# A batch normalization between two graph layers: ScalarE's square root and a fifth of the normalizing ahead of the weight copies, the weight folding behind the column sums, and the stores of h cut by partitions over two queues

## The chip, the cores and the metric

The kernel runs on one core of a Trainium2 chip, as one launch. The metric is device microseconds from start to end. The engines that matter here are TensorE (PE), VectorE (DVE), ScalarE (ACT), GpSimd (POOL) and SyncE (SP, which only issues DMAs). Each runs its own instructions in order; semaphores order them against each other. DMAs are carried out by 16 DMA engines, which all issuing engines share.

## The reference, cut to what matters

Two graph layers work on 3125 nodes of 256 features and 50,000 edges. Between them lies the part that the change touches: x after the first layer is normalized per row, cut at zero, and then normalized per column over all nodes.

```python
h = jnp.maximum(_layernorm(x, axis=-1), 0.0)
x = x + _L0_gnn_ref(h, ..., src, dst)              # graph attention, two layers
h = jnp.maximum(_layernorm(x, axis=-1), 0.0)
# _L1_gnn_ref begins:
mean = jnp.mean(feat, axis=0)
var = jnp.var(feat, axis=0)
h = (feat - mean) * jax.lax.rsqrt(var + EPS) * gamma + beta
feat_in = h @ W_in + b_in
feat_out = h @ W_out + b_out
a_in = jax.ops.segment_sum(feat_in[src] * iw[:, None], dst, num_segments=N)
a_out = jax.ops.segment_sum(feat_out[dst] * ow[:, None], src, num_segments=N)
xi = jnp.concatenate((a_in, a_out), axis=1) @ W_x2i + b_x2i
hh = h @ W_h2h                                      # then the gates of a GRU cell
```

## The kernel before, in words

The 3125 rows are held as 25 tiles of 125 rows, one row to a partition: `x_sb` is 125 partitions x 25 tiles x 256 columns. The kernel is a chain of stages. Each is one or more blocks; all engines meet at a barrier at its end, and GpSimd then clears the stage's semaphores (`end_stage`). Nothing of a stage begins before every engine and every awaited DMA of the one before is done.

The stage at issue lies between the aggregation of the first graph network (`ag2`) and that of the second (`ag3`). In it run side by side:

- GpSimd: four small memsets, then `send_back("bk3", ...)`: two halves of 28 indirect DMAs each, 56 in all. Each (line 1423) scatters 128 words of 4 bytes into `back` in HBM. `ag3` reads `back`. At its end GpSimd waits until all have landed (line 1433). It waits for no other engine after the memsets.
- SyncE: eleven loads (weights `w_io`, `w_x`, `w_h`, biases, gamma and beta), then five stores of the finished h (line 1624). Each store takes one part of five tiles: 125 partitions x 5 x 256 f32 values to `h_tab`, in pieces of 1 KB. SyncE waits for all five to land.
- VectorE: x = x + attention output / its sum (line 1679, 25 tiles); `row_stats` (mean and variance of each row, lines 629 to 642), in which ScalarE takes the square root (line 650); the normalizing of 25 tiles into `hb`, in five parts of five (line 1695); then, for the column statistics, subtracting the column mean (line 1702), and last the scaling and shifting of each part (lines 1712, 1713).
- ScalarE, in this order: two copies `w_t` (line 1662), five copies `wf` and `b_f` (lines 1666, 1667) for which it waits on TensorE's folding, then the square root of `row_stats` (line 650), then ReLU in place on each part (line 1720), squares into the memory of `acc` (line 1723), and the square root of the column variance (line 1725).
- TensorE, in this order: eight transposes of `w_io` (line 1644), the weight folding W_in x W_x2i and W_out x W_x2i and of the biases (lines 1651 to 1656), then two passes of column sums, 25 matmuls against a matrix of ones each (line 1733): over h, and over the squares.

The order on each engine is the order in which the blocks and lines are written: code of a later block on an engine stands behind all of its code of an earlier one. An f32 matmul or its weight load appears in the trace as two records. The folded weights `wf` and `b_f` are first read in `ag3`.

Of the kernel before, what the change touches and what calls it, by code (L numbers as in the profile page):

```python
# [5 lines left out]
ALU, ACT, AX = mybir.AluOpType, mybir.ActivationFunctionType, mybir.AxisListType  # L6
# [3 lines left out]
TN = 125  # L10
# [108 lines left out]
def build(nc, x, src, dst, edge_weight, edge_weight_n2, W1, a1, W2, a2, gamma, beta,  # L119
          W_in, b_in, W_out, b_out, W_x2i, b_x2i, W_h2h, out):  # L120
    ctx = ExitStack()
    with ctx:
# [1471 lines left out]
        with ExitStack() as scope:  # L1594
# [5 lines left out]
            third = sb("third", [1, 3], F32, scope)  # L1600
            with nc.Block() as block:
                @block.sync
                def _(sp):
# [18 lines left out]
                    for i in range(PARTS):  # L1622
                        sp.wait_ge(s_n, 2 * PARTS + i + 1)
                        sp.dma_start(h_tab[i * PT * TN:(i + 1) * PT * TN, :].rearrange("(t p) d -> p t d", p=TN),
                                     hb3[:, i * PT:(i + 1) * PT, 0:D]).then_inc(s_h, 16)
                    sp.wait_ge(s_h, 16 * PARTS)
# [11 lines left out]
                def _(pe):  # L1638
# [8 lines left out]
                    pe.wait_ge(s_fold, 4)  # L1647
                    for i in range(2):
                        for k in range(KD):
                            for m in range(KD):  # L1650
                                nc.tensor.matmul(bank[4 + 2 * i + k][:], w_t[:, i, (m * KD + k) * 128:(m * KD + k + 1) * 128],
                                                 w_x[:, 2 * i + m, :], start=(m == 0), stop=(m == KD - 1))
                    for i in range(2):
                        for m in range(KD):
                            nc.tensor.matmul(bank[2][0:3, :], b_cols[:, i, m, :], w_x[:, 2 * i + m, :], start=(i + m == 0), stop=False)
                    nc.tensor.matmul(bank[2][0:3, :], third[:], b_x[:], start=False, stop=True).then_inc(s_fold, 1)

                @block.scalar
                def _(act):
# [3 lines left out]
                    act.wait_ge(s_fold, 5)  # L1663
                    for i in range(2):
                        for k in range(KD):
                            nc.scalar.activation(wf[:, i, k, :], bank[4 + 2 * i + k][:], ACT.Copy)
                    nc.scalar.activation(b_f[:], bank[2][0:3, :], ACT.Copy)
# [14 lines left out]
                row_stats(block, "st2")  # L1682

                @block.vector
                def _(dve):
# [6 lines left out]
                    with dve.Fori(0, PARTS) as i:  # L1692
                        for k in range(PT):
# [22 lines left out]
                def _(act):  # L1716
                    for i in range(PARTS):
                        o = hb3[:, i * PT:(i + 1) * PT, 0:D]
# [257 lines left out]
```

## Time and profile before

| what | value |
|---|---|
| time, median of 3 runs | 2564.75 us (2563.12 to 2565.99) |
| the profiled execution, its own time | 2575.25 us |
| its span, first to last instruction | 2572.8 us |
| PE busy | 1896.3 us, 74% |
| DVE busy | 1564.3 us, 61% |
| ACT busy | 484.1 us, 19% |
| POOL busy | 1664.2 us, 65% |
| mean granted clock of TensorE | 0.745 of full speed |
| this stage in the span | from about 1727.9 us to 1838.3 us |

The shares are averages over many stages. For one stage the page is read only to find it; what counts is the timeline of each engine between two barriers. Times in the timelines are microseconds from the start of the span. "SPq" and "DVEq" are the queues (sequencers) of those engines: a DMA row on SPq shows how long the issuing took, not the transfer.

### The profile page before, as it was taken

Reading aid. Unit: us, or ns where it says so; the run is one execution under the profiler, and the core shown is the slowest. Engines: PE = TensorE matmul, PEld = TensorE weight load, DVE = VectorE, ACT = ScalarE, POOL = GpSimd, SP = SyncE. Lnnn points to the kernel's source line nnn. Section 1 sums busy time; section 2 is a strip of 40 time slices with the busy share of each in tenths; the row PEclk is TensorE's granted clock in tenths of the full one; section 3 lists DMA queues with packets and bytes.
Section 4 is the critical chain, followed back from the end, with each engine's and each line's share of the span. In section 5 each row is a group of like instructions: output and inputs, shape, how many; then the busy total and the mean of one; then the engine's idle time right before and its main releaser. Section 6 shows DMA issues by size and latency. Waiting matters only on the chain. (4 is left out here: it accounts for less than half of the span.)

```text
span 2572.8 us, 44175 instructions
## 1 busy us (share of the span) xinstructions
PE 1896.3 (74%) x9034; PEld 1222.4 (48%) x9035; DVE 1564.3 (61%) x5065; ACT 484.1 (19%) x1904; POOL 1664.2 (65%) x1762
## 2 busy tenths in 40 slices
PE   3674772666766765551889997876199999999985
PEld 2334661444444443551333333334177777777752
DVE  6467996777777775773555555555344444444456
ACT  2200002555555554000000000002000000100024
POOL 4307776777777767766777777767465656656532
PEclk9755555778777788555555556557599999999999
DMA  8997860333333331971333333330455555555423
GB/s 233 302 329 163 161 126 23 106 105 106 105 106 106 105 94 51 245 180 31 105 105 105 105 104 105 105 117 5 153 172 180 187 159 184 165 179 190 158 88 114
DMA packets 154182, 351.25 MB, mean 137 GB/s; under 512 B 40017, under 2 KB 60681, under 8 KB 150784
## 3 DMA queue, kind: packets, MB, share of 16 engines
q1 hardware_dynamic: 77392, 180.84, 24.1%
q0 software_dynamic: 73536, 166.29, 22.8%
q10 hardware_dynamic: 3154, 3.20, 0.6%
q14 instruction: 87, 0.71, 0.1%
q8 instruction: 13, 0.21, 0.0%
HBM read 283.37 MB, written 66.82 MB: 136 GB/s over the span
## 5 line engine op out<-in xcount | busy, mean ns | idle before, releaser
L1023 POOL DMA_INDIRECT ag_rowb<-z_tab,ag_ixb x832 | 789.9, 949 | 269.1 <-issue 223.8
L1133 DVE TENSOR_TENSOR acc<-acc,bank 125x261 f32 (+2 forms) x1248 | 526.7, 422 | 547.9 <-PE bank L1167 506.0
L1167 PE MATMUL bank<-ag_rowb,ag_selb 128*125 128x257 f32 (+1 forms) x1664 | 699.4, 519 | 162.1 <-DMA ag_rowb<-h_tab,ag_ixb 57.8
L1167 PEld LDWEIGHTS bank<-ag_rowb,ag_selb 128*125 128x125 f32 x1664 | 344.8, 238 | 511.3 <-DVE ag_selb L1113 283.6
L1023 POOL DMA_INDIRECT ag_rowb<-h_tab,ag_ixb x416 | 394.3, 948 | 236.4 <-PE bank L1167 123.9
L1423 POOL DMA_INDIRECT back<-stage_bw,stage_bp x392 | 402.7, 1027 | 134.0 <-issue 122.4
L1823 PE MATMUL bank<-hb,base_block 125*125 125x257 f32 (+1 forms) x1450 | 373.1, 380 | 0.0
L1171 PE MATMUL bank<-ag_scl,ag_selb 128*125 128x261 f32 x832 | 293.0, 505 | 55.9 <-ACT ag_scl L1043 23.1
L1823 PEld LDWEIGHTS bank<-hb,base_block 125*125 125x125 f32 (+1 forms) x1450 | 271.6, 187 | 44.4
L1171 PEld LDWEIGHTS bank<-ag_scl,ag_selb 128*125 128x125 f32 x832 | 192.8, 249 | 136.6 <-DVE ag_selb L1116 65.4
L874 PE MATMUL bank<-s_part,es_sel_o 125*128 125x100 bf16 (+1 forms) x2496 | 155.7, 234 | 138.1 <-DVE es_sel_o L852 50.8
L1043 ACT ACTIVATE ag_scl<-ag_rowb,w_all 128x64 f32<-128x64 f32 x832 | 237.8, 333 | 0.0
L1326 PE MATMUL bank<-key_part,ident_b 98*128 98x512 bf16 x297 | 125.4, 557 | 141.9 <-DVE match L1339 110.5
L1035 ACT ACTIVATE ag_ixb<-dst_index 128x8 int32 (+1 forms) x156 | 31.0, 204 | 967.8 <-PE bank L1167 870.0
L874 PEld LDWEIGHTS bank<-s_part,es_sel_o 125*128 125x128 bf16 x2496 | 139.4, 124 | 147.3 <-issue 94.0
L1113 DVE TENSOR_SCALAR ag_selb<-col,dst_local,dst_weight 128x125 f32<-128x125 f32 x416 | 156.0, 376 | 36.9 <-PE bank L1167 34.9
L1113 DVE TENSOR_SCALAR ag_selb<-col,dst_local,w_all 128x125 f32<-128x125 f32 x416 | 148.9, 358 | 35.7 <-PE bank L1167 35.4
L1116 DVE TENSOR_SCALAR ag_selb<-col,dst_local 128x125 f32<-128x125 f32 x416 | 123.8, 298 | 59.8 <-PE bank L1171 46.3
L1120 DVE TENSOR_TENSOR ag_scl<-ag_rowb,w_all 128x128 f32<-128x128 f32 x416 | 119.4, 287 | 27.5 <-DMA ag_rowb<-z_tab,ag_ixb 24.0
L1339 DVE SCALAR_TENSOR_TENSOR match<-bank,key_col,upto 128x128 bf16<-128x128 f32 x392 | 125.0, 345 | 13.9 <-PE bank L1332 11.9
L1041 ACT ACTIVATE ag_scl<-w_all 128x5 f32 (+1 forms) x416 | 85.7, 206 | 218.1 <-DMA ag_rowb<-z_tab,ag_ixb 176.3
L1326 PEld LDWEIGHTS bank<-key_part,ident_b 98*128 (+1 forms) x297 | 26.3, 116 | 189.9 <-issue 164.7
(310 smaller groups left out, 1632.2 us busy)
## 6 DMA issues: line engine op xcount, KB each, us to landing
back<-zero SPq DMA_DIRECT2D x25, 1812.5 KB, 26.4
base_block<-back SPq DMA_DIRECT2D x25, 1812.5 KB, 8.4
es_rows_l<-row_local SPq DMA_DIRECT2D x104, 256.0 KB
es_rows_o<-row_other SPq DMA_DIRECT2D x104, 256.0 KB
ag_rowb<-z_tab,ag_ixb POOLq DMA_INDIRECT x832, 2.8
ag_rowb<-h_tab,ag_ixb POOLq DMA_INDIRECT x416, 4.0
back<-stage_bw,stage_bp POOLq DMA_INDIRECT x392
gate_tab<-base_res SPq DMA_DIRECT2D x25, 250.0 KB
```

Of the source, the lines that this page charges most:

```text
L874: nc.tensor.matmul(o, sel_o[0:TN, b, k * CH:(k + 1) * CH], s_part[:, m, 0:H * NT], start=(m == 0), stop=(m == 2))
L1023: nc.gpsimd.indirect_dma_start(rows[:, k % RB, 0:D], None, table, bass.IndirectOffsetOnAxis(ap=ix[:, k:k + 1], axis=0)).then_inc(s_rows[k ...
L1043: last = nc.scalar.activation(scaled[:, k % RING, h * HID:(h + 1) * HID], rows[:, k, h * HID:(h + 1) * HID], ACT.Copy, scale=w_all[:, bass ...
L1113: nc.vector.tensor_scalar(o, col[:, 0:TN], it["local"][:, bass.ds(n, 1)], weight[:, bass.ds(n, 1)], ALU.is_equal, ALU.mult).then_inc(s_sel, 1)
L1116: nc.vector.tensor_scalar(o, col[:, 0:TN], it["local"][:, bass.ds(n, 1)], None, ALU.is_equal).then_inc(s_sel, 1)
L1133: nc.vector.tensor_tensor(o, o, bank[k % BANKS][0:TN, 0:W], ALU.add).then_inc(s_added, 1)
L1167: nc.tensor.matmul(o[:, 0:W], sel[:, k % RING, :], rows[:, k, 0:W], start=True, stop=True).then_inc(s_product, 1)
L1171: nc.tensor.matmul(o[:, 0:W], sel[:, k % RING, :], scaled[:, k % RING, :], start=True, stop=True).then_inc(s_product, 1)
L1326: last = nc.tensor.matmul(bank[4 + b][:], ident_b[0:BP, bass.ds(s + self.first, 1)].to_broadcast([BP, 128]), key_part[:, m, :], start=(m = ...
L1339: return nc.vector.scalar_tensor_tensor(match[:, b, k, :], bank[4 + b][:, k * CH:(k + 1) * CH], key_col[:, bass.ds(j, 1)], upto[:], ALU.is ...
L1423: nc.gpsimd.indirect_dma_start(back, bass.IndirectOffsetOnAxis(ap=stage_bp[:, h, k:k + 1], axis=0), stage_bw[:, h, k:k + 1], None).then_in ...
L1823: last = nc.tensor.matmul(bank[4][0:TN, 0:HW], self.block_in[0:high, b, t * TN:(t + 1) * TN], hb[0:high, t * HW:(t + 1) * HW], start=(t == ...
```

## The change

Five things change.

1. The folding matmuls move from ahead of both column sums to behind them on TensorE; the eight transposes stay in front.
2. ScalarE's copies `wf` and `b_f` move to the end of its program in the stage. Only the two `w_t` copies stay ahead of the square root.
3. `row_stats` is called with a semaphore `s_ln`, and so also computes `shift` = -mean x rstd and signals that it is done (lines 643 to 645).
4. VectorE normalizes four tiles of each part instead of five. ScalarE does the fifth straight from `x_flat`, with ReLU, scale and bias in one instruction, and its in-place ReLU then covers four tiles.
5. Each store of a part is cut by partitions into 0 to 64 (SyncE's queue), 64 to 112 and 112 to 125 (ScalarE's queue). SyncE waits for all fifteen. ScalarE's folding copies stand behind its ten stores.

```diff
+            def store_part(eng, i, lo, hi):
+                eng.dma_start(h_tab[i * PT * TN:(i + 1) * PT * TN, :].rearrange("(t p) d -> p t d", p=TN)[lo:hi],
+                              hb3[lo:hi, i * PT:(i + 1) * PT, 0:D]).then_inc(s_h, 16)
...
                         sp.wait_ge(s_n, 2 * PARTS + i + 1)
-                        sp.dma_start(h_tab[i * PT * TN:(i + 1) * PT * TN, :].rearrange("(t p) d -> p t d", p=TN),
-                                     hb3[:, i * PT:(i + 1) * PT, 0:D]).then_inc(s_h, 16)
-                    sp.wait_ge(s_h, 16 * PARTS)
+                        store_part(sp, i, 0, 64)
+                    sp.wait_ge(s_h, 16 * 3 * PARTS)
...
-                row_stats(block, "st2")
+                s_ln = sem("bn_ln")
+                row_stats(block, "st2", s_ln)
...
                     with dve.Fori(0, PARTS) as i:
-                        for k in range(PT):
+                        for k in range(PT - 1):
...
                 def _(act):
+                    act.wait_ge(s_ln, 1)
                     for i in range(PARTS):
-                        o = hb3[:, i * PT:(i + 1) * PT, 0:D]
+                        t = (i + 1) * PT - 1
+                        nc.scalar.activation(hb3[:, t, 0:D], x_flat[:, t * D:(t + 1) * D], ACT.Relu, scale=rstd[:, t:t + 1], bias=shift[:, t:t + 1])
+                        o = hb3[:, i * PT:t, 0:D]
                         act.wait_ge(s_n, i + 1)
                         nc.scalar.activation(o, o, ACT.Relu).then_inc(s_a, 1)
...
                     nc.scalar.activation(vec[:, 3, :], vec[:, 3, :], ACT.Sqrt, bias=eps[0:TN, :]).then_inc(s_q, 1)
+                    for i in range(PARTS):
+                        act.wait_ge(s_n, 2 * PARTS + i + 1)
+                        for lo, hi in ((64, 112), (112, TN)):
+                            store_part(nc.scalar, i, lo, hi)
+                    act.wait_ge(s_fold, 5)
+                    for i in range(2):
+                        for k in range(KD):
+                            nc.scalar.activation(wf[:, i, k, :], bank[4 + 2 * i + k][:], ACT.Copy)
+                    nc.scalar.activation(b_f[:], bank[2][0:3, :], ACT.Copy)
```

The same folding lines stand unchanged in TensorE's program, behind the column sums.

How TensorE's program of the stage stands before the change (`w_io`, `w_t` are weights, `hb` is h, `acc` holds the squares):

```order
L1644 MATMUL bank<-ident,w_io 128x128 x8
L1651 MATMUL bank<-w_x,w_t 128x512 x8
L1655 MATMUL bank<-w_x,b_cols 3x512 x4
L1656 MATMUL bank<-b_x,third 3x512
L1727 UNCONDITIONAL_BRANCH
L1733 MATMUL bank<-hb,ones 125x256 x25
L1733 MATMUL bank<-acc,ones 125x256 x25
```

The same place with the change:

```order
L1648 MATMUL bank<-ident,w_io 128x128 x8
L1729 UNCONDITIONAL_BRANCH
L1735 MATMUL bank<-hb,ones 125x256 x25
L1735 MATMUL bank<-acc,ones 125x256 x25
L1741 MATMUL bank<-w_x,w_t 128x512 x8
L1745 MATMUL bank<-w_x,b_cols 3x512 x4
L1746 MATMUL bank<-b_x,third 3x512
```

The thirteen folding matmuls have moved from ahead of the fifty column-sum matmuls to behind them.

ScalarE's program from the stage's start, before the change:

```order
L1662 ACTIVATE w_t<-bank 128x512 x2
L1666 ACTIVATE wf<-bank 128x512 x4
L1667 ACTIVATE b_f<-bank 3x512
L647 UNCONDITIONAL_BRANCH
L650 ACT_TABLE_LOAD
L650 ACTIVATE rstd<-rstd,eps 125x25
L1715 UNCONDITIONAL_BRANCH
L1720 ACTIVATE hb<-hb 125x5x256 x5
```

The same place with the change:

```order
L1656 ACTIVATE w_t<-bank 128x512 x2
L647 UNCONDITIONAL_BRANCH
L650 ACT_TABLE_LOAD
L650 ACTIVATE rstd<-rstd,eps 125x25
L1705 UNCONDITIONAL_BRANCH
L1710 ACTIVATE hb<-x_sb,shift,rstd 125x256
L1713 ACTIVATE hb<-hb 125x4x256
```

The table load and the square root now stand directly behind the `w_t` copies; the pair of lines 1710 and 1713 comes five times. The copies `wf` and `b_f` (now lines 1726 and 1727) have moved to the end of the stage.

## Rows read from the trace of the kernel before

**Rows 1.** Timeline of SP's queue: start us, us, engine, line, what.
```profile
1801.79 25.05 SPq L1624 DMA_DIRECT2D h_tab<-hb  x5
1838.45 0.37 SPq L1765 DMA_DIRECT2D base_block<-back  x1
```

**Rows 2.** Timeline of ACT: start us, us, line, what, [idle before, releaser].
```profile
1742.73 1.09 ACT L1662 ACTIVATE w_t<-bank 128x512 f32<-128x512 f32 x2 [57.02 <-PE bank L1644]
1758.34 2.06 ACT L1666 ACTIVATE wf<-bank 128x512 f32<-128x512 f32 x4 [14.52 <-PE bank L1656]
1760.83 1.28 ACT L650 ACT_TABLE_LOAD   x1
1762.13 0.32 ACT L650 ACTIVATE rstd<-rstd,eps 125x25 f32<-125x25 f32 x1
1765.17 1.27 ACT L1720 ACTIVATE hb<-hb 125x1280 f32<-125x1280 f32 x1 [2.72 <-DVEq L1697]
...
1838.34 0.50 ACT L1035 ACTIVATE ag_ixb<-dst_index 128x8 int32<-128x8 int32 x4 [41.87 <-PEq L131]
```

**Rows 3.** Timeline of DVE.
```profile
1749.28 0.19 DVE L639 SCALAR_TENSOR_TENSOR rstd<-rstd,spread 125x25 f32<-125x25 f32 x1
1762.48 0.32 DVE L642 RECIPROCAL rstd<-rstd 125x25 f32<-125x25 f32 x1 [13.01 <-ACT rstd L650]
1763.37 1.73 DVE L1695 TENSOR_SCALAR hb<-x_sb,mean,rstd  x5 [0.58 <-DVE rstd L642]
...
1811.99 1.49 DVE L1713 TENSOR_TENSOR hb<-hb,vec 125x1280 f32<-125x1280 f32 x1
```

**Rows 4.** Timeline of POOL in the same stage.
```profile
1732.54 7.19 POOL L1423 DMA_INDIRECT back<-stage_bw,stage_bp  x1 [0.30 <-issue]
1740.03 0.96 POOL L1423 DMA_INDIRECT back<-stage_bw,stage_bp  x1 [0.30 <-issue]
...
1810.16 1.22 POOL L1423 DMA_INDIRECT back<-stage_bw,stage_bp  x1 [0.30 <-issue]
```

**Rows 5.** Timeline of ACT and DVE at the first use of row_stats.
```profile
41.17 1.28 ACT L650 ACT_TABLE_LOAD   x1
...
46.75 0.32 ACT L650 ACTIVATE rstd<-rstd,eps 125x25 f32<-125x25 f32 x1 [4.29 <-DVEq L640]
...
47.45 0.19 DVE L644 SCALAR_TENSOR_TENSOR shift<-mean,rstd 125x25 f32<-125x25 f32 x1
...
47.71 1.09 ACT L1442 ACTIVATE pr_hbuf<-x_sb,shift,rstd 125x256 f32<-125x256 f32 x2 [0.65 <-DVEq L645]
```

**Rows 6.** Timeline of PE: the two passes of column sums.
```profile
1766.49 12.83 PE L1733 MATMUL bank<-hb,ones 125*125 125x256 f32 x50 [8.19 <-ACT hb L1720]
1782.66 12.74 PE L1733 MATMUL bank<-acc,ones 125*125 125x256 f32 x50 [3.35 <-ACT acc L1723]
```

**Rows 7.** Windows: busy (x), PE, PEld, DVE, ACT, POOL, granted clock, DMA share, GB/s.
```profile
1769.00:1770.00 1.00, 1.00 (x3) 0.77 (x3) 1.00 (x4) 0.00 (x0) 0.92 (x1) 0.50 0.02 1
1770.00:1771.00 1.00, 1.00 (x6) 0.82 (x5) 0.36 (x2) 0.79 (x1) 0.70 (x2) 0.96 0.02 1
...
1784.00:1785.00 1.00, 1.00 (x4) 0.81 (x3) 1.00 (x2) 0.87 (x2) 0.94 (x1) 0.50 0.02 1
```

**Rows 8.** Windows, for the DMA share and the GB/s in the last columns.
```profile
1733.00:1734.00 1.00, 0.00 (x0) 0.00 (x0) 1.00 (x3) 0.00 (x0) 1.00 (x1) 0.50 1.03 346
1828.00:1832.00 4.00, 0.00 (x0) 0.00 (x0) 0.00 (x0) 0.00 (x0) 0.00 (x0) 0.50 0.34 120
1814.00:1819.00 5.00, 0.00 (x0) 0.00 (x0) 0.00 (x0) 0.00 (x0) 0.00 (x0) 0.50 0.39 26
1837.00:1838.00 1.00, 0.00 (x0) 0.00 (x0) 0.00 (x0) 0.00 (x0) 0.00 (x0) 0.50 0.00 1
```

**Rows 9.** DMA issues of the page: KB each, median us to landing.
```profile
ag_rowb<-z_tab,ag_ixb POOLq DMA_INDIRECT x832, 2.8
ag_rowb<-h_tab,ag_ixb POOLq DMA_INDIRECT x416, 4.0
```

More of the change, by code:

```diff
@@ L1646, in _ @@
                         last.then_inc(s_fold, 1)
[L1647 to L1656, printed above, removed]
                 @block.scalar
@@ L1662, in _ @@
                         nc.scalar.activation(w_t[:, i, :], bank[2 + i][:], ACT.Copy).then_inc(s_fold, 1)
[L1663 to L1667, printed above, removed]
                 @block.vector
@@ L1734, in _ @@
                         last.then_inc(done, 1)
+                    pe.wait_ge(s_fold, 4)
+                    for i in range(2):
+                        for k in range(KD):
+                            for m in range(KD):
+                                nc.tensor.matmul(bank[4 + 2 * i + k][:], w_t[:, i, (m * KD + k) * 128:(m * KD + k + 1) * 128],
+                                                 w_x[:, 2 * i + m, :], start=(m == 0), stop=(m == KD - 1))
+                    for i in range(2):
+                        for m in range(KD):
+                            nc.tensor.matmul(bank[2][0:3, :], b_cols[:, i, m, :], w_x[:, 2 * i + m, :], start=(i + m == 0), stop=False)
+                    nc.tensor.matmul(bank[2][0:3, :], third[:], b_x[:], start=False, stop=True).then_inc(s_fold, 1)
             end_stage()
```

## The prediction

> **What bounds the kernel now.** The page's shares say little, since only one stage of many is touched; I used its slices to find the stage and then read the timelines engine by engine between its barriers. First the end, then back.
>
> The next stage's first instructions come at 1838.34 on ScalarE and 1838.45 on SP [rows 1, 2]. VectorE has finished the last part of h at 1811.99 + 1.49 = 1813.48 [rows 3], and GpSimd's last scatter is issued at 1810.16 + 1.22 = 1811.38 [rows 4]. From 1813.5 to 1838.3 no engine computes: 24.9 us in which only the five stores of h run. The end of the stage is set by SP waiting for them. While they run undisturbed the DMA engines are busy 0.34 of the time and move 120 GB/s; the weight loads at the stage's start reached a share of 1.03 and 346 GB/s [rows 8]. So the stores use about a third of the engines, 0.34 x 16 = 5.4, fully. The reader is to see that share, not the GB/s alone: the stores are not slow, they are narrow. 125 partitions divide by 5 and by no larger number up to 16, which fits.
>
> Behind this stands the chain that makes h. VectorE's statistics are ready at 1749.28 + 0.19 = 1749.47, yet the reciprocal behind the square root comes at 1762.48, after 13.01 us of idling [rows 3]. ScalarE does not wait for statistics there: it waits 14.52 us for TensorE's folding, copies from 1758.34, loads its table at 1760.83 and takes the root at 1762.13 [rows 2]. That is an avoidable 12 us on the chain.
>
> Third, GpSimd's 56 scatters, which wait for nobody. They are hidden now. They end 26 us ahead of the next stage, and the change does not make them fewer.
>
> **The change part by part.**
>
> *The square root moved up.* It now stands behind the `w_t` copies, which end at 1742.73 + 1.09 = 1743.82 [rows 2]. The 1.28 us table load stands ahead of the wait in the program; at the first use of this helper it began at 41.17 and was over long before the root at 46.75 [rows 5], so I cost it at nothing, hidden by VectorE's statistics; it would cost 1.28 if not. I take the root about 0.1 us behind 1749.47, at 1749.57.
>
> *The added shift.* From the root to the shift it took 47.45 - 46.75 = 0.70 [rows 5]: shift at 1750.27, done at 1750.46 with its 0.19. The wait before the first normalizing was 0.58 [rows 3], so that begins at 1751.05 instead of 1763.37. ScalarE can start its own first tile 47.71 - 47.45 = 0.26 behind the shift's start, at 1750.53; a pair of these takes 1.09 [rows 5], so one is done before VectorE's four.
>
> *Four tiles instead of five.* A part took 1.73 for five tiles and reached ScalarE 1765.17 - 1763.37 = 1.80 after its start [rows 2, 3]. Without one tile (0.35) that is 1.45: 1752.50. The in-place ReLU shrinks from 1.27 to 4/5 of it, 1.02; the sums start 1.07 behind its start instead of 1766.49 - 1765.17 = 1.32 [rows 2, 6]: at 1753.57, which is 12.9 us earlier than 1766.49. The saving of the other four parts is worth nothing: the 50 records fill 12.83 us without a gap [rows 6], so TensorE sets that pace.
>
> *The clock of the sums.* TensorE ran at the lower level (0.50, 1.2 GHz) until 1770 and at the upper (2.4 GHz) from there, with 3.5 us of the first pass at the lower; the second pass meets the lower level once more, at 1784 [rows 7]. Before the first pass TensorE idled 8.19 us [rows 6]; with the change it idles about 11 us, and it was at the lower level in either case. I take 12.83 again. If the rise comes 3 us later, 1.5 us is lost; if the drop in the second pass stays away, about 1.6 us is won.
>
> Everything behind runs as before, 12.9 us earlier: VectorE's last part at 1800.6, the first store at 1801.79 - 12.9 = 1788.9.
>
> *The folding behind the sums.* It took at most 1758.34 - 1743.82 = 14.5 us [rows 2]. The second sums end at 1782.66 + 12.74 - 12.9 = 1782.5, so it is over by 1797.0, before ScalarE asks. ScalarE's copies took 1760.83 - 1758.34 = 2.5 us and now stand behind its ten store issues. Their cover is the flight of the last store and the scatters; they end at about 1800.6 + 0.7 (two issues of about 0.37, SP's row for one [rows 1]) + 2.5 = 1803.8. Nobody in this stage reads them. Without cover they would cost 2.5 us.
>
> *The stores.* 3.2 MB in five parts of 0.64 MB, one every (1813.48 - 1801.79) / 4 = 2.9 us. 64 and 48 divide by 16, and 13 pieces can use 13 engines. At 346 GB/s [rows 8] a part takes 1.85 us, less than 2.9, so no queue builds up; the last part, issued at 1800.7, has landed at about 1800.7 + 1.85 + 2 = 1804.5, where the 2 us for start and completion are my estimate, below the 2.8 of a gather [rows 9]. A page agrees on the width: the Trainium skill ("DMA: Bandwidth & Descriptors", section on why a DMA increments its semaphore by 16) says that a DMA from SP or ACT runs on the largest number of engines up to 16 that divides the slowest dimension. By that rule 125 gives 5, 5/16 = 0.31 beside the trace's 0.34, and the split gives 16, 16 and 13.
>
> *What is late next.* The store tail would allow 1838.3 - 1805 = 33 us. The scatters don't. Their last issue ended at 1811.38. While VectorE applies scale and shift one takes 1.22 us instead of 0.96 [rows 4]. That work is five parts of 2.9 us, begun near 1798.8; 12.6 us of it lay beside the scatters and now all of it does, which adds less than two times 0.26, say 0.35 us: 1811.7. Landing isn't shown for a scatter; the nearest rows are GpSimd's gathers, 2.8 and 4.0 us at the median [rows 9]. Bounds: 1 us and, if landings are delayed as in the rival below, 8. I take 2.8, the gather in a stage with light traffic: 1814.5. The stores' bytes were over by 1837 [rows 8], at least 1.3 us ahead of 1838.34 with their completion in it; landing and completion are one here, so I take 1.2 behind the scatters: 1815.7.
>
> **Sum.** 1838.3 - 1815.7 = 22.6 us, with 4.0 for the landing 21.4; I say 22. Later stages shift as a whole. The profiled execution took 2575.25 us (span 2572.8): it becomes 2553.25 (span 2550.8). That execution was 10.5 us above the median of 2564.75; the same 22 off the median gives 2542.8.
>
> **The rivals.**
>
> *Landings stick.* Between 1814 and 1819 the engines moved 26 GB/s at a share of 0.39 [rows 8], in the middle of the stores, with the last scatters just issued. If that belongs to small scattered writes mixing with wide ones, it can fall on the last scatters, which now set the end. Landing 7 to 8 us late instead of 2.8 costs 5 and up: next stage at 1820 to 1823, 15 to 18 us won, 2547 to 2550. For it: the row. Against: the stores should be over 7 us before the last scatter.
>
> *The split doesn't widen anything.* Then only the 12.9 us of the chain are won: 2551.9. For it: no row shows SP and ScalarE issuing at once. Against it: the share of 0.34 says that engines are free, and the loads filled them [rows 8]. The Trainium skill ("DMA: Bandwidth & Descriptors", rules for kernel authors) says that two transfers of disjoint partition halves serialize, and that spreading DMAs over the issuing engines adds no bandwidth. By that rule the gain would stay at 12.9; it speaks of transfers that already use all engines, which the stores here don't.
>
> *Scatters are held up by wide stores; this is the one that ends slower.* One scatter issue took 7.19 us instead of 0.96, beginning at 1732.54, while the loads ran at a share near 1 [rows 4, 8]. GpSimd now sets the end, so every such hold goes onto it whole, 6.2 us each. About ten scatters lie beside the stores. One or two holds leave 15.8 or 9.6 us won (2549, 2555); three leave 3.4 us (2561.4, no change); from the fourth on it is a loss: 22 - 24.9 = 2.9 us slower (2567.7), with five 9 us (2574). Against it: the very next issue, at 1740.03, took 0.96 again, VectorE was also running a dense loop at the time, and the stores are to fill the engines only 1.85 of every 2.9 us.
>
> **How the numbers follow.** The forecast has 0.63, its own range 2540.5 to 2545.5. Sticking landings 0.17; one or two holds 0.08; no widening 0.05; three holds or another loss of that size 0.04; four or more 0.03. No change is taken as within 0.2%, 5.1 us, which is about what a measurement of this kernel can tell. Faster: 0.63 + 0.17 + 0.08 + 0.05 = 0.93. Same 0.04, slower 0.03. The range runs from 2540 (a landing in 1 us, and a median 1 us lower) to 2552.5, which takes in the sticking landings, one hold and the case without widening, and leaves out some 0.15.
>
> **What would show it.** The reciprocal of line 642 waits under 1 us, at about 1750, with the table load before it. The sums start near 1753.6 and last 12 to 15 us. A DMA share near 1 in bursts beside the stores, with over 300 GB/s, and SP's issues short instead of 25.05 us in all. VectorE ends near 1800.6. Folding copies end before the last scatter. The next stage starts at 1815 to 1817, released by GpSimd. It is wrong if the stores still end last, if the share stays at 0.34, if an issue of line 1423 takes several us in the second half, or if the next stage comes later than 1820. A time above 2560 would mean that GpSimd's stream itself was stretched.

## The result and the profile after

The changed kernel takes 2553.58 us (median of 6 runs, 2550.86 to 2557.42) beside 2564.47 us before (6 runs, 2561.72 to 2568.94). The ratio is 0.9956, its 95% interval 0.9942 to 0.9970: 10.9 us are gone, not 22. The profiled execution took 2552.92 us with a span of 2550.5 us.

The two profiled spans differ by 22.3 us, and that must not be read as the forecast's 22. The stage began at 1727.8 us before and at 1717.7 us after, and nothing ahead of it was changed: 10.1 us of the difference belongs to the execution shown of before, which lay 10.5 us above its kernel's median. The stage itself, from barrier to barrier, went from 110.4 us to 98.1 us. That is 12.3 us, close to the 10.9 of the medians. From here on stages are compared by this length. It comes from one execution of each kernel; the same kernel gave 98.1 and 97.7 us (after and e1).

The chain that makes h came out nearly as forecast. Timeline of ScalarE, the changed kernel (start us, us, line, what, [idle before, releaser]):

```profile
1735.51 1.28 ACT L650 ACT_TABLE_LOAD   x1
1739.46 0.32 ACT L650 ACTIVATE rstd<-rstd,eps 125x25 f32<-125x25 f32 x1 [2.67 <-DVEq L640]
1740.42 0.60 ACT L1710 ACTIVATE hb<-x_sb,shift,rstd 125x256 f32<-125x256 f32 x1 [0.65 <-DVEq L645]
1742.27 1.06 ACT L1713 ACTIVATE hb<-hb 125x1024 f32<-125x1024 f32 x1 [1.24 <-DVEq L1687]
...
1793.52 2.06 ACT L1726 ACTIVATE wf<-bank 128x512 f32<-128x512 f32 x4 [17.91 <-DVE hb L1703]
1795.44 0.57 ACT L1727 ACTIVATE b_f<-bank 3x512 f32<-3x512 f32 x1
```

VectorE, then TensorE, in the same stage:

```profile
1739.81 0.32 DVE L642 RECIPROCAL rstd<-rstd 125x25 f32<-125x25 f32 x1 [0.44 <-ACT rstd L650]
1740.15 0.19 DVE L644 SCALAR_TENSOR_TENSOR shift<-mean,rstd 125x25 f32<-125x25 f32 x1
1740.82 1.38 DVE L1685 TENSOR_SCALAR hb<-x_sb,mean,rstd  x4 [0.48 <-DVE shift L644]
...
1791.12 1.49 DVE L1703 TENSOR_TENSOR hb<-hb,vec 125x1280 f32<-125x1280 f32 x1
```

```profile
1743.38 13.98 PE L1735 MATMUL bank<-hb,ones 125*125 125x256 f32 x50 [9.01 <-ACT hb L1713]
1760.70 13.84 PE L1735 MATMUL bank<-acc,ones 125*125 125x256 f32 x50 [3.35 <-ACT acc L1716]
```

Windows of the two passes, with the granted clock ahead of the last two columns:

```profile
1748.00:1749.00 1.00, 1.00 (x4) 0.80 (x3) 0.59 (x2) 0.36 (x2) 0.79 (x1) 0.50 0.02 1
1749.00:1750.00 1.00, 1.00 (x5) 0.83 (x4) 0.77 (x2) 1.00 (x2) 0.90 (x1) 0.85 0.02 1
...
1763.00:1764.00 1.00, 1.00 (x4) 0.81 (x3) 1.00 (x2) 0.87 (x2) 1.00 (x2) 0.50 0.02 1
```

The reciprocal idles 0.44 us where it idled 13.01 [rows 3]; the table load lies in the time in which ScalarE waits for the statistics. The sums begin 25.7 us into the stage instead of 38.7 (13.0 earlier, forecast 12.9), but each pass lasts 1.1 us longer than before [rows 6], so VectorE ends h 74.9 us into the stage instead of 85.7: 10.8 us earlier.

The stores are wide now. Windows of the stage's end (us, then busy time and instructions of PE, PEld, DVE, ACT, POOL, the granted clock, the DMA share and GB/s), and SP's queue:

```profile
1782.00:1796.00 14.00, 3.88 (x9) 0.51 (x7) 10.47 (x8) 2.48 (x5) 11.19 (x10) 0.80 0.87 222
1797.00:1804.00 7.00, 0.00 (x0) 0.00 (x0) 0.00 (x0) 0.00 (x0) 5.02 (x6) 0.50 0.02 0
1804.00:1810.00 6.00, 0.00 (x0) 0.00 (x0) 0.00 (x0) 0.00 (x0) 0.00 (x0) 0.50 0.00 0
```

```profile
1780.93 12.31 SPq L1603 DMA_DIRECT2D h_tab<-hb  x5
1816.00 0.34 SPq L1777 DMA_DIRECT2D base_block<-back  x1
```

The engines are busy 0.87 of the time and move 222 GB/s, instead of 0.34 and 120 [rows 8]. From 1797 on nothing of the stores is left, and still the next stage begins only at 1815.9. What stands between is on GpSimd. Its last scatter, its wait for the landings (line 1433) and the sequencers at the end of the block (line 1606; duration in ns, then the start in us):

```profile
1802.58 0.96 POOL L1423 DMA_INDIRECT back<-stage_bw,stage_bp  x1 [0.30 <-issue]
```

```profile
L1433 POOLq EVENT_SEMAPHORE  x1: 17/17/17, 1810.2 to 1810.2; - x1
```

```profile
L1606 SPq COMPARE_BRANCH  x1: 38/38/38, 1797.5 to 1797.5; - x1
...
L1606 POOLq COMPARE_BRANCH  x1: 46/46/46, 1810.3 to 1810.3; - x1
L1606 POOLq DRAIN  x1: 4632/4632/4632, 1810.4 to 1810.4; - x1
L1606 SPq EVENT_SEMAPHORE  x1: 17/17/17, 1815.2 to 1815.2; - x1
```

SP is through with its wait for the stores at 1797.5. GpSimd's last scatter is issued at 1802.58 + 0.96 = 1803.54. It has landed at 1810.2, 6.7 us later. Then comes GpSimd's DRAIN, the instruction with which each engine ends a block; here it takes 4.63 us, to 1815.0; the barrier and the next stage's start take the last 0.9. So 12.35 us lie behind the last scatter, where the forecast had 4.0.

Both were there to be read before. The same two lines of the kernel before (line 1601 is the block's end there):

```profile
L1433 POOLq EVENT_SEMAPHORE  x1: 17/17/17, 1824.4 to 1824.4; - x1
```

```profile
L1601 POOLq DRAIN  x1: 4632/4632/4632, 1824.6 to 1824.6; - x1
L1601 SPq COMPARE_BRANCH  x1: 38/38/38, 1837.4 to 1837.4; - x1
```

The landing came 13.0 us behind the last issue of 1811.38 [rows 4], and the drain ran from 1824.6 to 1829.2 under the stores. With the stores out of the way it stands in the open.

### The profile page after: what moved, and what is told of

The parts are those of the page before. It is cut to its first block and busy times, and to the rows that moved or that the text cites. A ratio compares the mean times of both kernels' runs of the same rounds, so it can differ in the third digit from the quotient of the medians.

```text
span 2550.5 us, 44176 instructions
## 1 busy us (share of the span) xinstructions
PE 1899.5 (74%) x9034; PEld 1224.9 (48%) x9035; DVE 1559.1 (61%) x5061; ACT 485.6 (19%) x1909; POOL 1665.2 (65%) x1762
## 5 line engine op out<-in xcount | busy, mean ns | idle before, releaser
L1041 ACT ACTIVATE ag_scl<-w_all 128x5 f32 (+1 forms) x416 | 85.7, 206 | 219.2 <-DMA ag_rowb<-z_tab,ag_ixb 178.9
```

## The experiments

Unless said otherwise the edits are to the changed kernel. "Stage" is the length from barrier to barrier in the profiled execution; ratios are against the kernel before on the same chip, with the 95% interval; the kernel before itself took 2565.9 to 2577.3 us there, so ratios and not times are compared.

| run | time, us | ratio [interval] | stage, us | last issue to landed, us |
|---|---|---|---|---|
| before | 2564.47 | | 110.4 | 13.0 |
| after | 2553.58 | 0.9956 [0.9942, 0.9970] | 98.1 | 6.7 |
| e1 changed kernel again | 2562.19 | 0.9939 [0.9926, 0.9952] | 97.7 | 7.3 |
| e2 stores split only | 2566.22 | 0.9954 [0.9939, 0.9968] | 97.8 | 8.8 |
| e3 order only | 2568.50 | 0.9958 [0.9944, 0.9971] | 105.2 | 13.9 |
| e4 early drain | 2561.27 | 0.9935 [0.9921, 0.9949] | 95.3 | |
| e5 half the scatters | 2535.64 | 0.9875 [0.9858, 0.9891] | 80.2 | 1.4 |
| e6 stores behind the scatters | 2567.43 | 0.9992 [0.9981, 1.0004] | 106.9 | 6.5 |
| e7 loads late | 2554.01 | 0.9941 [0.9924, 0.9957] | 96.1 | 6.9 |
| e8 stores from SP only | 2554.33 | 0.9947 [0.9930, 0.9963] | 97.2 | 6.5 |
| e9 halves swapped | 2548.21 | 0.9931 [0.9910, 0.9951] | 92.0 | 1.2 |
| e10 in turns, early drain | 2543.03 | 0.9912 [0.9897, 0.9927] | 88.0 | |
| e11 folding first | 2554.47 | 0.9958 [0.9944, 0.9971] | 97.2 | 6.6 |
| e12 normalizing on VectorE | 2553.92 | 0.9956 [0.9944, 0.9969] | 97.8 | 6.5 |
| e13 in turns, early drain, swapped | 2535.88 | 0.9871 [0.9855, 0.9888] | 83.0 | |
| e14 padding spread | 2549.03 | 0.9928 [0.9912, 0.9945] | 92.6 | 1.2 |
| e15 padding first | 2551.34 | 0.9936 [0.9919, 0.9953] | 92.4 | 1.2 |
| e16 in turns, early drain, spread | 2539.10 | 0.9892 [0.9875, 0.9908] | 83.4 | |

With an early drain there is no separate wait to read. In e5 and e6 the wait has no row either; there the last column goes to the start of the drain behind it, some 0.2 us later than the wait's own row in the other runs.

### The parts of the change

**e1: the changed kernel once more**, beside e2, e3 and e4.

> The changed kernel once more, beside the others of this call. Both theories: 0.9956 times the kernel before, 10 to 12 us less; stage from barrier to barrier 98 us instead of 110.

The stage took 97.7 us, and GpSimd's drain ended it again. The change repeats.

**e2: only the split of the stores.** The folding matmuls and their copies are back in their places of before, and so are the normalizing and `row_stats`:

```diff
-                row_stats(block, "st2", s_ln)
+                row_stats(block, "st2")
...
-                        for k in range(PT - 1):
+                        for k in range(PT):
```

> The kernel before, with only the stores of h cut in three by partitions over the queues of SyncE and ScalarE. Theory A (GpSimd's tail, that is its last scatter's landing and the drain behind it, sets the end of the changed kernel's stage): the two gains overlap, and the split alone already reaches what the whole change reaches, 10 to 14 us less than before, stage 96 to 99 us. Theory B (the end of the changed stage still follows the chain that makes h): the chain here is 10.8 us longer, so the stage is 98 + 10.8 = 109 us and the gain at most 2 us.

**e3: only the order**, with the stores whole and from SP:

```diff
-                        store_part(sp, i, 0, 64)
-                    sp.wait_ge(s_h, 16 * 3 * PARTS)
+                        store_part(sp, i, 0, TN)
+                    sp.wait_ge(s_h, 16 * PARTS)
...
-                        for lo, hi in ((64, 112), (112, TN)):
-                            store_part(nc.scalar, i, lo, hi)
```

> The changed kernel with its stores of h in one piece of 125 partitions from SyncE again. Theory A: the stores set the end again, as before, only 10.8 us earlier: 7 to 11 us less than before, and GpSimd's drain ends ahead of the stores; this and the split alone then add up to about twice what the whole change brings. Theory B: this alone brings what the whole change brings, too, but the split alone brings nothing, and the sum of the two is the whole.

The split alone gives the whole of it, 97.8 us, although VectorE ends 85.5 us into the stage, 10.3 later than in e1: the chain of h is not on the path. The block's end in e2:

```profile
L1606 POOLq DRAIN  x1: 4632/4632/4632, 1819.8 to 1819.8; - x1
L1606 SPq COMPARE_BRANCH  x1: 38/38/38, 1821.3 to 1821.3; - x1
```

The drain ends at 1824.4, 3.1 us behind SP. The order alone shortens the stage by 5.2 us, less than the 7 to 11 expected, because there too GpSimd is last, not the stores. The block's end in e3:

```profile
L1606 POOLq DRAIN  x1: 4632/4632/4632, 1829.9 to 1829.9; - x1
L1606 SPq COMPARE_BRANCH  x1: 38/38/38, 1830.6 to 1830.6; - x1
```

The drain ends at 1834.5, 3.9 us behind SP. The narrow stores, moved forward, still lie beside the last scatters, whose landing takes 13.9 us there. The two gains, 12.6 and 5.2, do not add up to the whole change's 12.7 (e1), because either makes GpSimd the last. The medians of the whole kernel separate the two less clearly: they lie 11.1 us (e2) and 8.8 us (e3) below the kernel before, 15.1 for e1, and the intervals of e2 and e3 overlap. That the order alone gives less than the split is read from one profiled execution of each.

**e11: the folding back ahead of the sums** on TensorE, **e12: all tiles of the normalizing on VectorE**, **e8: all fifteen stores from SP's queue**:

```diff
e8:
-                        store_part(sp, i, 0, 64)
+                        for lo, hi in ((0, 64), (64, 112), (112, TN)):
+                            store_part(sp, i, lo, hi)
...
-                        for lo, hi in ((64, 112), (112, TN)):
-                            store_part(nc.scalar, i, lo, hi)
e12:
-                        for k in range(PT - 1):
+                        for k in range(PT):
...
-                        nc.scalar.activation(hb3[:, t, 0:D], x_flat[:, t * D:(t + 1) * D], ACT.Relu, scale=rstd[:, t:t + 1], bias=shift[:, t:t + 1])
-                        o = hb3[:, i * PT:t, 0:D]
+                        o = hb3[:, i * PT:(i + 1) * PT, 0:D]
```

> The changed kernel with TensorE's folding matmuls ahead of the column sums again; ScalarE's copies stay at the end. Theory A (GpSimd sets the end): the sums start when the folding is over, 6 to 8 us later, the chain gets 4 to 8 us longer, and the time does not move by more than 0.2%, since some 14 us lie between the last store's landing and GpSimd's end. If the chain mattered it would be 4 to 8 us slower than the changed kernel.

> The changed kernel with VectorE normalizing all five tiles of a part again. Theory A: the start of the sums comes 0.6 us later and nothing else moves; same time within 0.2%. TensorE's passes keep 12.7 to 14 us each, by the phase of the clock.

> The changed kernel with the same three pieces of each store, all from SyncE's queue. If it is the cut into 64, 48 and 13 partitions that makes the stores wide, the DMA share beside them stays near 0.9, the stores land within 1 us of the changed kernel's, and the time is the same within 0.2%. If the second queue makes them wide, the share falls towards 0.34 and the stage grows by some 7 us as with one piece.

Stages of 97.2, 97.8 and 97.2 us: none of these edits is worth anything while GpSimd ends the stage. In e11 the sums begin later and run 11.08 and 12.57 us instead of 13.98 and 13.84, in e12 13.22 and 12.74. In e8 one queue alone keeps the engines busy 0.89 of the time at 205 GB/s, and the stores are landed 78.0 us into the stage (79.8 in the changed kernel), so the second queue brings nothing; cutting by partitions does. The window in e8:

```profile
1782.00:1794.00 12.00, 1.37 (x3) 0.08 (x2) 8.00 (x6) 2.50 (x5) 9.26 (x10) 0.69 0.89 205
```

### What stands behind the last scatter

**e5: only the first 28 of the 56 scatters** of this stage. The words of the second half are not written.

```diff
-                    send_back("bk3", pool, part2, ROUNDS)
+                    send_back("bk3", pool, part2, ROUNDS, halves=1)
```

> The changed kernel with one half, 28, of this stage's 56 scatters left out, so the second half of the list is never written to the table. Theory A (GpSimd's stream, landing and drain set the end): the stage falls until the stores of h end it, which land near 80 us after its start: stage about 81.5 us instead of 98, some 16 us less than the changed kernel. Theory B (the chain and the stores set the end): nothing changes. It also shows how long the landing of scatters takes with no store of h anywhere near: if the 7 us in the changed kernel come from the stores, it is 1 to 2 us here, as in the two other stages with scatters.

The block's end in e5:

```profile
L1606 POOLq DRAIN  x1: 2345/2345/2345, 1761.9 to 1761.9; - x1
...
L1606 SPq COMPARE_BRANCH  x1: 38/38/38, 1794.5 to 1794.5; - x1
```

With GpSimd out of the way the stage ends with the stores, 80.2 us. The drain takes 2345 ns for 28 scatters and 4632 for 56, some 83 ns each. It doesn't grow on: the two earlier stages of the kernel before that send 168 back have 4635 and 4617 ns. In those each half of a round waits for the same half of the round before, so at most 56 are under way at once.

**e4: GpSimd's drain ahead of its wait** for the landings, so that the two run together:

```diff
+            pool.drain()
             for h in range(2):
                 pool.wait_ge(s_free[h], (last - first) * 16 * HALF_B)
```

> The changed kernel with one drain of GpSimd put between its last scatter and the waits for their landing, in all three places that scatter into this table. Theory A, with the 4.6 us drain at the block's end as one of its terms: that drain now runs beside the landing, the one at the block's end takes 0.05 us, and the stage shrinks by up to 4.6 us; the two other scatter stages by about 1.2 us each, the time of a landing there: 4 to 7 us less than the changed kernel. Rival: the 4.6 us are the price of any drain that begins after the landings, then nothing changes or 4.6 us are paid twice.

The early drain is over 9.5 us behind the last issue, where landing and drain in a row took 7.3 + 4.6 in e1; the one at the block's end is left with 43 ns. The stage took 95.3 us, 2.4 less than e1, about half of the 4.6 that the drain takes, and the time fell by 0.9 us where 4 to 7 were expected. The ratios of e4 and e1 overlap: in the whole kernel this alone isn't shown to be a gain.

**e6: the stores behind the scatters**, so that no store flies while they land:

```diff
                     send_back("bk3", pool, part2, ROUNDS)
+                    pool.sem_inc(s_sent, 1)
...
+                    sp.wait_ge(s_sent, 1)
+                    act.wait_ge(s_sent, 1)
```

> The changed kernel with all stores of h held back until GpSimd's scatters have landed. If the stores lengthen the landing (7 us behind the last issue, against 1.2 us in the two other stages with scatters), it falls to 1 to 2 us and GpSimd is through some 5 us earlier; the stage then ends with 3.2 MB of stores behind it, about 10 us at 320 GB/s or more, so it gets 0 to 6 us longer than the changed kernel's. If the landing is the scatters' own, it stays at 7 us and the stage is 98 + 6 = 104 us.

GpSimd's last scatter in e6:

```profile
1807.97 0.95 POOL L1423 DMA_INDIRECT back<-stage_bw,stage_bp  x1 [0.30 <-issue]
```

The drain, which begins when the wait is over, starts at 1815.4. So the landing took 6.5 us at most with no store near, and the rival of landings that stick beside wide stores is not what is seen in the changed kernel: there the stores are over 6 us ahead of the last issue, and the landing takes the same.

**e9: the two halves' words swapped**, so that what the second half sent goes out first:

```diff
-                at = (g * 2 + h) * HALF_B
+                at = (g * 2 + (h ^ swap)) * HALF_B
...
-                    send_back("bk3", pool, part2, ROUNDS)
+                    send_back("bk3", pool, part2, ROUNDS, swap=1)
```

> The changed kernel with this stage's two halves of scatters in the other order. Their landing takes 6 to 7 us behind the last issue, 1.4 us when the second half is left out, and 6.3 us with no store near. If the cause is which words the second half writes, the landing behind the last issue falls to 1 to 2 us here, and the time by up to 5 us. If it is the number sent without a wait between them (56 against 28), it stays at 6 to 7 us and so does the time.

With as many scatters and stores as before, the landing is over 1.2 us behind the last issue (1804.61):

```profile
L1433 POOLq EVENT_SEMAPHORE  x1: 17/17/17, 1805.8 to 1805.8; - x1
```

So it hangs on which words go last. The 392 scatters of the kernel hold 50,176 words for 50,000 edges; 176 are padding, in the last two scatters. The last one holds padding alone. Of words with the same key in one scatter the kernel sends only the first to its cell, so 127 of these 128 go to spare addresses, and those lie next to each other. **e14 spreads the spare addresses**, 392 words apart, in the same region:

```diff
-                c(g.iota(dump[:], [[128, EC]], base=0, channel_multiplier=1, allow_small_or_imprecise_dtypes=True))
+                c(g.iota(dump[:], [[1, EC]], base=0, channel_multiplier=EC, allow_small_or_imprecise_dtypes=True))
```

> The changed kernel with one edit: the spare words that words without a place of their own are written to (the 176 that fill up the last two of the 392 scatters above all) lie 392 words apart within a scatter instead of next to each other; as many words go to as many addresses of the same region. Theory P: the landing of 6.7 us belongs to the last scatter, whose 128 words are padding and go to 128 neighbouring words of HBM, 512 bytes, and pile up there. Then the wait for landings ends about 1.2 us behind the last issue as with swapped halves, the stage takes about 98 - 5.5 = 92.5 us, 0.9935 or so. Theory Q: the landing hangs on something else of the second half's words (their rows of back, their count in flight); then it stays at 6.5 to 7.3 us and the stage at 98.

**e15 issues the second half in reversed order**, the padding first and everything to the same addresses as in the changed kernel:

```diff
-                for k in range(HALF_B):
+                for k in (range(HALF_B) if not (back_first and h) else reversed(range(HALF_B))):
```

> The changed kernel with the 28 scatters of the last stage's second halves issued in reversed order, so that the one of padding alone goes out first of its half and 27 scatters, some 34 us, follow it. The same words go to the same addresses. Theory P (the padding scatter alone lands slowly): its landing is over long before the last issue, the wait ends 1.2 us behind it, the stage takes about 92.5 us. Theory Q (the whole half's words land slowly): the wait still ends 6.5 to 7.3 us behind the last issue, stage 98 us.

GpSimd's last scatter and the wait behind it in e14:

```profile
1805.43 0.96 POOL L1423 DMA_INDIRECT back<-stage_bw,stage_bp  x1 [0.30 <-issue]
```

```profile
L1433 POOLq EVENT_SEMAPHORE  x1: 17/17/17, 1807.6 to 1807.6; - x1
```

The landing fell to 1.2 us in both, and the stage to 92.6 and 92.4 us. The padding, in the last two scatters of 56, cost the stage 5.5 us. That the neighbouring addresses are the cause, and not the position alone, is shown by e14, where only the addresses differ. How the chip spends that time isn't shown: between 1804 and 1810 the DMA share of the changed kernel is 0.00. The Trainium skill ("DMA: Bandwidth & Descriptors", section Specifications) says that a transfer below 512 B is carried out as a read-modify-write. That holds for the 4-byte words of every scatter here, those that land in 1.2 us too, so by itself it doesn't tell the two apart. The 127 neighbouring words lie within 512 B; that such writes have to follow each other is a guess that would fit, and no run here shows it.

In the whole kernel the 5.5 us are only just visible: e9, e14 and e15 have ratios of 0.9928 to 0.9936, the versions that keep the slow landing and a stage of 96.1 to 98.1 us (after, e1, e2, e7, e8, e11, e12) 0.9939 to 0.9958, and taken one by one the intervals overlap.

### What holds GpSimd's issues

In before and after alike, the third scatter takes 7.19 us [rows 4]. The slower rival had blamed the loads. **e7 lets the loads start behind VectorE's update of x**:

```diff
+                    sp.wait_ge(s_upd, 1)
...
                         sp.dma_start(to, of).then_inc(s_w, 16)
...
+                    dve.sem_inc(s_upd, 1)
```

> The changed kernel with the stage's loads of weights held back until VectorE's loop over x (scalar_tensor_tensor, 25 tiles) is over. One scatter is held for 7.19 us in every run so far. If the loads hold it, it takes about 1 us here and GpSimd ends 6 us earlier, 4 to 6 us less than the changed kernel; the chain gets 3 to 6 us longer, without effect. If VectorE's loop with its two inputs from SBUF holds it, the 7.19 us stay and the time is that of the changed kernel.

Timelines of GpSimd, VectorE and SP in e7:

```profile
1725.06 7.20 POOL L1423 DMA_INDIRECT back<-stage_bw,stage_bp  x1 [0.30 <-issue]
...
1721.44 9.98 DVE L1670 SCALAR_TENSOR_TENSOR x_sb<-acc,spread,x_sb  x25 [0.39 <-DVE spread L1665]
...
1731.60 0.39 SPq L1619 DMA_DIRECT2D w_io<-in_L_gnn_W_in  x1
```

The hold stays, 7.20 us, with no load issued before 1731.60. It begins within VectorE's loop of line 1670, 25 instructions with two input tensors each in SBUF, and lasts until 1732.26, 0.84 us behind the loop's end at 1731.42. The stage took 96.1 us, 1.6 less than e1: with the work behind the loads later, the subtraction of the column mean missed GpSimd's two copies, and the last issue came 83.6 us into the stage instead of 84.8.

In the kernel before the hold ends 0.84 us behind the loop too (1739.73 against 1738.89): the scatter is let go when the loop is over. What follows the loop is as dense but has one tensor as input, and holds nothing. In the changed kernel:

```profile
1718.81 9.98 DVE L1668 SCALAR_TENSOR_TENSOR x_sb<-acc,spread,x_sb  x25 [0.39 <-DVE spread L1663]
1729.41 8.27 DVE L632 BATCH_NORM_STATS2 stats<-x_sb  x25 [0.62 <-DVEq L1669]
```

```profile
1722.43 7.19 POOL L1423 DMA_INDIRECT back<-stage_bw,stage_bp  x1 [0.30 <-issue]
1729.93 0.96 POOL L1423 DMA_INDIRECT back<-stage_bw,stage_bp  x1 [0.30 <-issue]
```

**e10 breaks that loop up**: updates of x and row statistics in turns, with a wait for VectorE's end after every fifth, no loop instruction, and the early drain of e4:

```diff
+                    for t in range(5):
+                        update(t)
+                    c(dve.drain())
+                    for t in range(5, NT):
+                        update(t)
+                        count(t - 5)
+                        if t % 5 == 4:
+                            c(dve.drain())
...
+            pool.drain()
```

> Meant as a version ahead of both kernels: the changed kernel with the early drain of e4, and with VectorE's updates of x and its row statistics taken in turns (one scalar_tensor_tensor, one bn_stats of five tiles before) instead of one loop behind the other. If a dense loop of two-input instructions of VectorE holds the scatter, the 7.19 us go to 1 to 2 us, GpSimd ends 5 to 6 us earlier and the stage is about 90 us, 15 to 20 us less than before by the clock of the runs. Rival: the scatter is held as long by any dense VectorE work; then each of several scatters is held a little and GpSimd's end moves by under 2 us; the chain gets 2 to 3 us longer in either case.

The same place in e10, GpSimd and VectorE:

```profile
1722.64 1.12 POOL L1424 DMA_INDIRECT back<-stage_bw,stage_bp  x1 [0.30 <-issue]
1724.06 1.14 POOL L1424 DMA_INDIRECT back<-stage_bw,stage_bp  x1 [0.30 <-issue]
...
1723.18 0.47 DVE L1668 SCALAR_TENSOR_TENSOR x_sb<-acc,spread,x_sb 125x256 f32<-125x256 f32 x1
1723.56 0.42 DVE L1671 BATCH_NORM_STATS2 stats<-x_sb 125x6 f32<-125x256 f32 x1
```

No scatter takes more than 1.2 us there. The last issue comes 77.9 us into the stage instead of 85.8, and the stage takes 88.0 us. The Trainium skill ("SBUF — State Buffer", section "SBUF: two separate sides") says that VectorE and GpSimd share a pair of ports as an exclusive lock, which a VectorE instruction with two SBUF inputs holds against a GpSimd instruction that reads SBUF, for the whole instruction. The trace agrees that it is this kind of instruction. The hold, though, is 7.19 us where one instruction takes 0.48: some fifteen of them went through one after another while the scatter waited, and with statistics of one input in between it got through.

What decides whether a scatter is kept that long isn't shown. The first two scatters beside the same loop took 1.15 and 1.24 us, and beside the five subtractions of the column mean, which also have two inputs in SBUF, the longest took 2.25:

```profile
1757.86 7.11 DVE L1692 TENSOR_TENSOR hb<-hb,vec 125x1280 f32<-125x1280 f32 x5
```

```profile
1757.93 2.25 POOL L1423 DMA_INDIRECT back<-stage_bw,stage_bp  x1 [0.30 <-issue]
```

**e13 puts the swap into e10**, **e16 the spread addresses instead of it**:

> The changed kernel with three edits at once: the update and the row statistics of VectorE in turns, the words of the two halves of each round swapped in the last send_back, and GpSimd's drain ahead of its wait. The interleaving alone with the early drain gave a stage of 88.0 us, the swap alone 92.0, the change itself 97.7 to 98.1. If landing and drain are separate terms and the swap works as before, the scatters' last issue ends about 78 us behind the stage's start, the landing takes under 2 us, the early drain about 4.7 us from that issue, and the next stage begins 78 + 4.7 + 1 = 84 us behind the start, with SP's stores landed at about 77: 4 us less than the interleaved version, about 0.985 to 0.990 of the time before. If instead the drain cannot begin to count down until the landings would have come in any case (9 us behind the last issue, as in the two runs with an early drain), the swap changes nothing here and the stage stays at 88 us, 0.991.

> The version with update and statistics in turns and the early drain, with the spare words spread as in e14 in place of the swapped halves of e13. Theory P: the same stage as e13, 83 to 84 us, with the early drain over 4.65 us behind the last issue, and 0.986 to 0.988 of the time before. Theory Q: as without it, 88 us and the drain over 9.1 us behind the last issue, 0.991.

The drain and the last scatter of e13:

```profile
L1433 POOLq DRAIN  x1: 21627/21627/21627, 1777.7 to 1777.7; - x1
```

```profile
1793.73 0.95 POOL L1424 DMA_INDIRECT back<-stage_bw,stage_bp  x1 [0.30 <-issue]
```

The drain is over at 1777.7 + 21.6 = 1799.3, 4.65 us behind the last issue: with the slow landing gone the drain's own length is left. Landing and drain are two terms. The stages took 83.0 and 83.4 us, and both versions beat both kernels: 0.9871 and 0.9892, with intervals that overlap. In e16 SP's wait for the stores is over at 1797.0 and GpSimd's drain 4.6 us behind its last issue of 1796.78, so GpSimd still ends the stage, now by 4.4 us.

## Why the prediction was wrong

The predicted 2542.8 us and the range up to 2552.5 lie below the measured 2553.58. Taken by the stage, 87.8 us were forecast (110.4 - 22.6) and 98.1 measured, 10.3 more.

- **The step that failed is the tail behind the last scatter**, the landing of 2.8 us and the 1.2 behind it. The mechanism was right: GpSimd's stream, not the stores, ends the stage (e1, e2, e3, e5, e11). The term was mis-sized: 12.35 us instead of 4.0, which is 8.35 of the 10.3. Of it the landing was 6.7 instead of 2.8, because the last scatters are padding to neighbouring addresses (e14, e15). What stands between the landing and the next stage took 5.7 instead of 1.2, because the drain of 4.63 us wasn't in the sum at all.
- The text said that the landing of a scatter isn't shown. It was: the event of line 1433 in the trace of before stood 13.0 us behind the last issue in this stage, and at 1194.9 behind an issue that ended at 1193.72 two stages earlier, 1.2 us. The gathers' medians of 2.8 and 4.0 us [rows 9] were the wrong row for it.
- **GpSimd's last issue** was forecast 83.9 us into the stage and came at 85.8, the other 1.9 of the 10.3. The sum had counted scale and shift beside the scatters and taken everything else as unchanged. Moved forward, VectorE's subtraction of the mean (line 1692) met GpSimd's two copies between the halves: they took 0.64 and 1.46 us instead of 0.22 and 0.32, and one scatter ahead of them 2.25 instead of 0.96. In e1, the same kernel, the last issue came at 84.8, so up to 1 us of this differs from execution to execution. In e7, where the subtraction came too late to meet the copies, they took 0.22 and 0.21 us and the last issue came at 83.6.
- **The sums** began as forecast, but took 13.98 and 13.84 us. TensorE's granted clock stood at 0.50 (1.2 GHz) until about 1749.3 in the first pass, 5.9 us of it against 3.5 before. In the second it stood there from the pass's start at 1760.7 to about 1766.4 (0.81 in the window from 1766 to 1767), 5.7 us, where before it lasted from about 1783.7 to 1787.1, 3.4 us; [rows 7] shows only one window of that. The first pass is the case which the text had priced at 1.5 us for a rise 3 us later; it lost 1.15, and the second pass, for which the text had priced a gain alone, lost 1.1. It cost nothing in the end: e11 had 11.08 and 12.57 and the same stage.
- **Square root, table load, shift and first part** were right to a few tenths of a us: the wait is 0.44 us, and no load of a table stands in it.
- **The stores** were right in kind: the share rose to 0.87. They moved 222 GB/s and not 346, and landed 4.9 us behind VectorE's end instead of 3.9. The rival by which a split widens nothing falls with e2. The real gain of 12.3 us is close to the 12.9 which that rival gave, and that is chance: e2 has the split without the chain's gain and the same stage.
- **The folding copies** ended at 1796.0, covered as forecast.
- **Rivals.** "Landings stick" named 2547 to 2550, with a landing of 7 to 8 us. That size was nearly right (6.7), the mechanism wasn't: e6 has it without stores. Nearest by the number alone were the split that widens nothing (2551.9) and two holds (2555), neither of which happened. In the kernels where stores do lie beside the last scatters it is seen on top, 8.8 us in e2 and 13.0 and 13.9 beside narrow stores. "Scatters are held up by wide stores" did not happen: no issue beside the stores took over 1.23 us, and by e7 and e10 the 7.19 us belong to VectorE's loop and not to the loads.

What stays open: how the writes to neighbouring addresses spend their 5.5 us, why the early drain in e4 gave only half of its length, why the drain stops growing at 4.63 us, and why VectorE's loop lets two scatters pass and keeps the third.

## What to carry to other kernels

When the thing that ends a stage is taken away, cost the runner-up to the barrier, not to its last instruction: ask for the landing event and the DRAIN of its queue in the trace of before, since both are there even while something else hides them. A store of 125 partitions is widened by cutting it into 64, 48 and 13 (share 0.34 to 0.87 and 0.89), and one queue is enough for that. Send padding to scattered addresses, or send it early.

## What the runs showed of the hardware that I had not expected

- With the padding to neighbouring addresses sent last, the scatters have landed 6.5 to 7.3 us behind the last issue, with no store beside them and a DMA share of 0.00 at the end; with it sent earlier or to addresses 392 words apart, 1.2 us (after, e1, e6, against e9, e14, e15).
- GpSimd's drain behind indirect DMAs takes 2.35 us for 28 and 4.63 us for 56 or 168, although all of them have landed.
- A loop of 25 VectorE instructions with two SBUF inputs holds up one GpSimd scatter for 7.19 us, until the loop is over, though not the two scatters before it; with one-input instructions in between the longest in that stretch is 1.2 us (e10, e13).
